# First mixer head of a decoder layer: three edits in the order of three engines

## The chip, the cores and the metric

The kernel runs on one core of one Trainium2 chip. The metric is the device time of one execution in microseconds; the kernel before has a median of 411.34 us over 3 runs (410.41 to 411.38).

## The reference

One decoder layer with layer norms behind each of its three parts, for x of 16 batches, 128 rows and 256 columns:

```python
x = _layernorm(x + _L0_attn_ref(x, ...), axis=-1)
x = _layernorm(x + _L0_xattn_ref(ctx_2048, ctx_2048, x, L0_xattn_ssm_kernel, L0_xattn_D, 8), axis=-1)
x = _layernorm(x + _L0_ffn_ref(x, ...), axis=-1)
```

The first part is attention with 16 heads in which only 32 chosen keys of each batch keep their values. The result, after its norm, is called x1 in the kernel. The second part, here called the mixer, multiplies the context with itself (k and v are both the context), convolves each product along the 256 positions with one filter per head, and weighs it with x1 as the query:

```python
kv = jnp.einsum('bhil,bhjl->bijhl', k_, v_)
...
y = jnp.fft.irfft(kv_f * kernel_f, n=fft_size)[..., :L]
out = y + kv * D[None, None, None, :, None]
out = jnp.einsum('bijhl,bhil->bjhl', out, q_)
```

It takes x1 reinterpreted: each mixer head h uses rows 8h to 8h+7 of every batch, so that head 0 already needs x1 of all 16 batches. The third part is a mixture of 16 experts with 2 chosen per row, beside one shared expert.

## The kernel before, in words

The kernel has a program of its own for each engine (TensorE, VectorE, ScalarE, GpSimd and the sync queue), written out by hand, and semaphores between them. Each engine works strictly in the order in which its program lists the instructions; a wait holds up everything listed behind it on that engine.

**Attention.** The function `step(b, j)` of each engine handles the steps b = 0 to 15, in a software pipeline: in step b TensorE weighs the values of batch b+1, projects batch b (`project`), and turns (transposes) the normalised row tile of batch b-2 (`turn_x1`, line 637). VectorE adds the residual and takes mean and variance of batch b (`layer1`, lines 971 to 982). GpSimd's `step` (line 1551) finishes the norm of batch b-1 (`norm`, four small instructions, lines 1497 to 1507) and adds the bias for batch b+1 (`residual`, line 1493). ScalarE's `step` (line 1328) copies the turned tile of batch b-3 from PSUM into x1q (`x1q_copy`, line 1318, two copies) and writes the row tile x1r of batch b-1 (`x1_out`, line 1310). The turned tiles of all batches pass through one PSUM tile, p_x: `turn_x1(b)` waits until batch b-1 has been copied out of it (line 640) and until the rows of batch b are written. `x1_out(b)` in turn waits until the turn of batch b-2 is done, since there are two row buffers.

**Seam.** After its 16 steps TensorE runs `turn_x1(14)`, `convolve(0, 0, 0)`, three waits for PSUM banks to be free, `turn_x1(15)` and `convolve(0, 1, 0)` (lines 667 to 687). ScalarE runs `x1_out(15)` and then the copies of batches 13, 14 and 15 (lines 1340 to 1343). GpSimd runs `norm(15)`, clears a small tile and enters the mixer.

**Mixer.** For each of 16 heads h, GpSimd forms the pair products in two parts (`multiply(h, f, j)`, f = 0 with one instruction at line 1542, f = 1 with two at lines 1545 and 1547), in a tile kv shared by all heads. TensorE convolves each part with a Toeplitz tile (`convolve`, three matmuls, lines 679 to 681): part 0 has 384 columns, part 1 has 192. VectorE multiplies the convolved parts with x1q (`products`, lines 1014 to 1021); it waits once, at line 1026, until x1q of all batches is there. ScalarE patches the wrapped shares, TensorE turns the products back while it sums them (`turn_back`, line 697), and VectorE, GpSimd and ScalarE add the residual and take the norm. In TensorE's order the convolutions of head h+1 stand ahead of `turn_back(h)`. `multiply(h, f)` waits until the same part of head h-1 has been convolved; `convolve(h, f)` waits for its pair product and until VectorE has used the same part of head h-1. For head 0 both products are made in the last two attention steps, 14 and 15, behind `residual` (lines 1560 to 1563).

**Transfers.** The sync queue stores each row tile of x1 to memory (line 445), then, per head, loads the context tile of head h+2 (line 452) and its Toeplitz tile (line 456), the x1 rows of a head (line 472) and one expert's weights (line 489). The first load of x1 rows waits until all 16 stores have landed. GpSimd's queue fills the buffer xsd with zeros from the tile `zeros`, which shares its memory with kv; `multiply(0, ...)` therefore waits for these transfers.

Of the kernel before, what the change touches and what calls it, by code (L numbers as in the profile page):

```python
# [14 lines left out]
B, S, D = 16, 128, 256  # L15
# [47 lines left out]
def decoder_layer(nc, x, constb, xT, ctxd, ker, skip, Wq, Wk, Wv, Wo, cols, rows, consts, gate, w13, w2, sw13, sw2, out):  # L63
    with ExitStack() as ctx:
# [6 lines left out]
        def sem(name):  # L71
            return ctx.enter_context(nc.semaphore(name))
# [237 lines left out]
        x1T_done = sem("x1T_done")  # L310
# [106 lines left out]
        def known(b):  # L417
            return isinstance(b, int)
# [117 lines left out]
        def _(pe):  # L536
# [100 lines left out]
            def turn_x1(b, j):  # L637
                pe.wait_ge(x1_ready, b + 1)
                if not (known(b) and b < 1):
                    pe.wait_ge(x1q_ready, b)  # L640
                for c in range(C):
                    last = pe.transpose(p_x[:, c, :], x1r[j][:, c * P:(c + 1) * P], ident)
                last.then_inc(x1T_done, 1)
# [9 lines left out]
            def step(b, j):  # L653
                if b + 1 < B:
                    weigh(b + 1, 1 - j)
                project(b, j)
                if b >= 2:
                    turn_x1(b - 2, j)
                if b + 2 < B:
                    turn_scores(b + 2, j)  # L660
                if b + 3 < B:
                    scores(b + 3, 1 - j)
                if b + 1 < B:
                    turn_attn(b + 1, 1 - j)
            for b in range(B):
                step(b, b % 2)
            turn_x1(B - 2, 0)


            def convolve(h, f, j):  # L670
                u = h * 2 + f
                pe.wait_ge(toe_in[j], 16 + 16 * (h // 2))
                pe.wait_ge(kv_made, u + 1)
                if h > 0:
                    pe.wait_ge(prod_done, u - 1)
                lo, n = SPLIT[f]
                k = [kv[:, c, lo:lo + n] for c in range(C)]
                o = [p_conv[f][:, c, 0:n] for c in range(C)]
                pe.matmul(o[0], toe[j][:, 0:P], k[0], start=True, stop=True)  # L679
                pe.matmul(o[1], toe[j][:, P:2 * P], k[0], start=True, stop=False)  # L680
                pe.matmul(o[1], toe[j][:, 0:P], k[1], start=False, stop=True).then_inc(conv_done, 1)  # L681
            convolve(0, 0, 0)
            pe.wait_ge(shifted_ready, B)
            pe.wait_ge(p_ready, B)
            pe.wait_ge(res_ready, B)
            turn_x1(B - 1, 1)
            convolve(0, 1, 0)


            def turn_back(h, j):  # L690
# [563 lines left out]
        def _(a):  # L1254
# [41 lines left out]
            def zero_share(b, j):  # L1296
                a.wait_ge(mx_ready, b + 1)
                a.activation(zero_e[j][:, :], mx[j][:, :], ACT.Exp, bias=half[:, 4:5]).then_inc(z_ready, 1)

            def exps(b, j):  # L1300
                a.wait_ge(t_done, b + 1)
                if not (known(b) and b < 1):
                    a.wait_ge(o_done, b)
                a.activation(probs[:, :, :], p_t[:, :, :], ACT.Exp).then_inc(p_ready, 1)  # L1304

            def attn_out(b, j):
                a.wait_ge(a_done, b + 1)
                a.copy(attnT[:, :, :], p_y[:, 0:256].rearrange("p (c s) -> p c s", c=C)).then_inc(aT_ready, 1)

            def x1_out(b, j):  # L1310
                a.wait_ge(shift1_ready, b + 1)
                if b >= 2:
                    a.wait_ge(x1_stored[j], (b - j) * 8)
                    a.wait_ge(x1T_done, b - 1)
                a.activation(x1r[j][:, :], res[j][:, :], ACT.Identity, bias=shift1[j][:, 0:1], scale=rstd[j][:, 0:1]
                             ).then_inc(x1_ready, 1)

            def x1q_copy(b):
                for lo, n in ((0, HEAD), (HEAD, WRAP - HEAD)):
                    last = a.copy(x1q[:, :, :, lo:lo + n, one(b)].rearrange("p h c i o -> p c h (i o)"),  # L1320
                                  p_x[:, :, :].rearrange("p c (h i) -> p c h i", i=HEAD)[:, :, :, 0:n])
                last.then_inc(x1q_ready, 1)
# [5 lines left out]
            def step(b, j):  # L1328
                attn_out(b, j)
                if b >= 3:  # L1330
                    a.wait_ge(x1T_done, b - 2)
                    x1q_copy(b - 3)
                if b >= 1:
                    x1_out(b - 1, 1 - j)
                if b + 2 < B:
                    zero_share(b + 2, j)
                    exps(b + 2, j)
            for b in range(B):
                step(b, b % 2)
            x1_out(B - 1, 1)  # L1340
            for b in range(B - 3, B):
                a.wait_ge(x1T_done, b + 1)
                x1q_copy(b)

# [121 lines left out]
        def _(g):  # L1466
# [16 lines left out]
            def blocks(b, j):  # L1483

                g.tensor_tensor(kbd[j][:, :, :, :],  # L1485
                                keyT[:, :, b * KEEP:(b + 1) * KEEP].rearrange("p c (o k) -> p c o k", o=1)
                                .to_broadcast([P, C, 8, KEEP]) if known(b) else
                                keyT[:, :, bass.ds(b * KEEP, KEEP)].rearrange("p c (o k) -> p c o k", o=1)
                                .to_broadcast([P, C, 8, KEEP]),
                                headmask.rearrange("p (c h k) -> p c h k", c=1, k=1).to_broadcast([P, C, 8, KEEP]),  # L1490
                                ALU.mult).then_inc(kbd_ready, 1)

            def residual(b, j):
                g.tensor_tensor(xbo[j][:, :], xall[:, one(b), 0:D].rearrange("p o d -> p (o d)"), rowb[:, 1, :],
                                ALU.add).then_inc(xbo_ready, 1)

            def norm(b, j):
                g.wait_ge(mv_ready, b + 1)
                g.tensor_tensor(vare[:, :], mv[j][:, 1:2], half[:, 0:1], ALU.add).then_inc(pool, 1)
                if b >= 1:  # L1500
                    g.wait_ge(shift1_ready, b)
                g.tensor_tensor(negmean[:, :], mv[j][:, 0:1], half[:, 2:3], ALU.mult).then_inc(pool, 1)
                g.wait_ge(pool, 2 * b + 1)
                g.tensor_tensor(rstd[j][:, :], vare[:, :], half[:, 1:2], ALU.pow).then_inc(rstd_ready, 1)
                g.wait_ge(pool, 2 * b + 2)
                g.wait_ge(rstd_ready, b + 1)
                g.tensor_tensor(shift1[j][:, :], negmean[:, :], rstd[j][:, :], ALU.mult).then_inc(shift1_ready, 1)
# [23 lines left out]
            def multiply(h, f, j):  # L1531
                u = h * 2 + f
                g.wait_ge(ctx_in[j], 16 + 16 * (h // 2))
                if not (known(h) and h < 1):
                    g.wait_ge(conv_done, u - 1)
                k, o = ctxr[j][:, :, :, :], kv
                kc, oc = (WRAP * B, C), (PAIRS, C)

                def part(ap, by, *dims):
                    return bass.AP(ap.tensor, ap.offset + by, [list(ap.ap[0]), *[list(d) for d in dims]])  # L1540
                if f == 0:
                    last = g.tensor_tensor(part(o, 0, oc, (HB, 3), (1, HB)), part(k, 0, kc, (0, 3), (1, HB)),  # L1542
                                           part(k, 0, kc, (B, 3), (1, HB)), ALU.mult)
                else:
                    g.tensor_tensor(part(o, 3 * HB, oc, (1, HB)), part(k, 0, kc, (1, HB)), part(k, 3 * B, kc, (1, HB)),
                                    ALU.mult)
                    last = g.tensor_tensor(part(o, 4 * HB, oc, (1, HB // 2)), part(k, 0, kc, (1, HB // 2)),
                                           part(k, 4 * B, kc, (1, HB // 2)), ALU.mult)
                last.then_inc(kv_made, 1)

            def step(b, j):
                if b + 3 < B:
                    g.wait_ge(s_done, b + 2)
                    blocks(b + 3, 1 - j)
                if b >= 1:
                    norm(b - 1, 1 - j)
                    if b + 1 < B:
                        g.wait_ge(res_ready, b)
                        residual(b + 1, 1 - j)
                if b >= B - 2:  # L1560

                    g.wait_ge(xsd_zeroed, 16 * RING)
                    multiply(0, b - (B - 2), 0)
            for b in range(B):
                step(b, b % 2)
            norm(B - 1, 1)
# [158 lines left out]
```

## Time and profile before

| | us |
|---|---|
| median of 3 runs | 411.34 (410.41 to 411.38) |
| the profiled execution, its own time | 408.59 |
| its span, first to last instruction | 406.8 |
| TensorE busy (matmuls) | 353.2 (87%) |
| TensorE loading weights | 259.5 (64%) |
| VectorE busy | 222.0 (55%) |
| GpSimd busy | 219.4 (54%) |
| ScalarE busy | 176.2 (43%) |
| mean granted TensorE clock | 0.968 of full |

All rows come from the one profiled execution. Times count from the first instruction of its span. In the rows PE is TensorE's matmuls, PEld its weight loads, DVE is VectorE, ACT ScalarE, POOL GpSimd and SPq the sync engine's queue; L642 is line 642 of the kernel. Names are those of memory tiles, so x1q appears as `roomy`, kv as `room`, and p_conv as `p_k` and `p_qs`. A bracket at the end of a row gives the idle time of that engine just before the instruction and what is inferred to have ended it. One fp32 matmul of the program shows as two or four records. The attention steps end near 113 us, the mixer runs from there to about 216 us.

### The profile page before, as it was taken

What the parts mean: (1) busy time and instruction counts of PE and PEld (TensorE: products, weight loads), DVE (VectorE), ACT (ScalarE), POOL (GpSimd) and SP (SyncE); (2) the same over time, 40 slices, a digit from 0 to 9 for tenths busy, and PEclk for the clock granted to TensorE, in tenths of its full rate; (3) what the DMA queues carried; (4) which work ended last, traced back from release to release, by engine and by line L of the source; (5) the groups of instructions that cost most, each with busy time, mean ns of one, the idle gap of its engine ahead of it and who ended that gap; (6) DMA issues with size and microseconds to landing.
All of it is one profiled execution on the core that took longest, in us unless ns stands there. A gap on an engine that the chain in (4) does not pass through costs nothing.

```text
span 406.8 us, 7050 instructions
## 1 busy us (share of the span) xinstructions
PE 353.2 (87%) x2129; PEld 259.5 (64%) x2129; DVE 222.0 (55%) x627; ACT 176.2 (43%) x497; POOL 219.4 (54%) x353
## 2 busy tenths in 40 slices
PE   1779889899958999999998999996999999997670
PEld 0265479799736878888886777763667667664220
DVE  6810359878717777887765342222455555553181
ACT  0213425666632344334462222221667776775043
POOL 3200187667646667766626977760344544554282
PEclk9999989999989999999996999998999999998997
DMA  8940049931134344443241489647988999872693
GB/s 246 366 123 2 0 170 363 366 136 40 34 100 103 110 118 127 122 119 97 79 87 37 112 245 247 211 156 85 176 157 179 177 169 157 199 143 79 200 330 105
DMA packets 88763, 61.76 MB, mean 152 GB/s; under 512 B 60328, under 2 KB 82136, under 8 KB 88728
## 3 DMA queue, kind: packets, MB, share of 16 engines
q1 hardware_dynamic: 80328, 35.34, 37.7%
q0 software_dynamic: 6736, 22.84, 18.2%
q10 hardware_dynamic: 1664, 3.15, 2.1%
q8 instruction: 18, 0.29, 0.3%
q14 instruction: 17, 0.14, 0.1%
HBM read 22.48 MB, written 26.24 MB: 120 GB/s over the span
## 4 chain that ended last, share of the span: by engine, by line
PE 60%; POOL 16%; DMA 10%; issue 6%; DVE 3%; SPq 2%; ACT 2%; ACTq 0%; POOLq 0%
PE p_t L840 8%; POOL xsd L1644 7%; PE p_o L697 7%; PE p_qs L818 6%; PE p_k L818 6%; PE p_k L679 3%; DMA x1d<-x1r 3%; PE p_k L681 3%; PE p_k L680 3%; PE p_qs L603 3%; DMA xall<-in_x_dram 3%; PE p_qs L828 2%; PE p_qs L634 2%; PE p_k L565 2%; PE p_o L619 2%
## 5 line engine op out<-in xcount | busy, mean ns | idle before, releaser
L1651 POOL DMA_INDIRECT ypd<-room,idw x47 | 45.1, 960 | 58.5 <-ACT room L1438 57.9
L840 PE MATMUL p_t<-roomy 88*128 x282 | 39.0, 274 | 1.5 <-ACT room L1438 1.5
L1644 POOL DMA_INDIRECT xsd<-w13room,pos x32 | 31.0, 968 | 9.7 <-issue 8.5
L1485 POOL TENSOR_TENSOR kbd<-shared_room,cst 128x512 f32<-128x512 f32 x16 | 16.7, 1049 | 30.2 <-ACT shared_room L1285 20.9
L1542 POOL TENSOR_TENSOR room<-ctxr 128x768 f32<-128x768 f32 x16 | 27.3, 1704 | 7.7 <-PE p_k L681 7.7
L840 PEld LDWEIGHTS p_t<-roomy 88*128 88x128 bf16 x282 | 26.7, 97 | 5.8 <-issue 2.2
L727 PE MATMUL p_qs<-sw13s,xp 128*128 128x352 bf16 x96 | 30.1, 324 | 0.0
L727 PE MATMUL p_k<-sw13s,xp 128*128 128x352 bf16 x96 | 30.1, 324 | 0.0
L818 PE MATMUL p_k<-w13room,xp 128*128 x144 | 26.3, 320 | 3.7 <-DMA xp<-xsd 3.3
L818 PE MATMUL p_qs<-w13room,xp 128*128 x138 | 25.4, 321 | 1.6 <-DMA xp<-xsd 0.9
L801 PE MATMUL p_o<-sw2s,shT 128*128 128x256 f32 (+1 forms) x96 | 24.3, 390 | 0.6 <-ACT shT L1414 0.6
L1135 DVE TENSOR_TENSOR sh<-probs,p_qs 128x352 f32<-128x352 f32 x16 | 8.3, 521 | 29.3 <-ACT probs L1394 29.3
L1357 ACT COPY x2T<-p_x 128x256 f32<-128x256 f32 x16 | 5.9, 372 | 41.8 <-PE p_x L706 41.8
L1438 ACT ACTIVATE room<-p_t,idw 128x256 f32<-128x256 f32 x47 | 22.3, 474 | 2.8 <-PE p_t L840 2.7
L818 PEld LDWEIGHTS p_k<-w13room,xp 128*128 128x128 bf16 x144 | 12.8, 98 | 13.8 <-issue 8.6
L1200 DVE TENSOR_TENSOR room<-room,p_k 128x176 f32<-128x176 f32 x24 | 8.1, 338 | 24.5 <-ACT room L1422 24.5
L801 PEld LDWEIGHTS p_o<-sw2s,shT 128*128 128x128 f32 (+1 forms) x96 | 18.3, 198 | 3.6 <-ACT shT L1414 0.9
L1210 DVE TENSOR_TENSOR roomy<-roomy 88x256 bf16<-88x256 f32 x47 | 19.8, 421 | 1.2 <-ACT roomy L1430 1.2
L818 PEld LDWEIGHTS p_qs<-w13room,xp 128*128 128x128 bf16 x138 | 12.4, 99 | 12.1 <-issue 7.2
L1200 DVE TENSOR_TENSOR room<-room,p_qs 128x176 f32<-128x176 f32 x23 | 7.8, 337 | 21.6 <-ACT room L1422 21.6
L1206 DVE TENSOR_TENSOR roomy<-p_qs,roomy 88x256 f32<-88x256 f32 x47 | 19.4, 413 | 0.1
L619 PE MATMUL p_o<-shared_room,probs 128*128 128x68 f32 x128 | 17.1, 278 | 2.0 <-ACT probs L1304 2.0
(246 smaller groups left out, 906.2 us busy)
## 6 DMA issues: line engine op xcount, KB each, us to landing
xsd<-room POOLq DMA_DIRECT2D x3, 2352.0 KB, 15.7
w13room<-ypd SPq DMA_DIRECT2D x16, 256.0 KB, 5.9
ctxr<-in_ctx_dram SPq DMA_DIRECT2D x16, 192.0 KB, 3.1
w13room<-in_w_dram SPq DMA_DIRECT2D x16, 176.0 KB, 3.2
xsd<-room POOLq DMA_DIRECT2D x1, 2156.0 KB, 27.7
w13room<-in_xT_dram ACTq DMA_DIRECT2D x4, 512.0 KB, 5.6
xall<-in_x_dram SPq DMA_DIRECT2D x4, 512.0 KB, 9.4
toe<-kerd SPq DMA_DIRECT2D x16, 128.0 KB, 3.2
```

The source lines that it names most:

```text
L619: last = pe.matmul(o_v[:, g, :, :], probs[:, g, :], vbd[:, one(b), g, :, :].rearrange("p o r d -> p (o r) d"), start=True, stop=True)
L697: last = pe.matmul(p_back[:, c * P:(c + 1) * P], shares(prod[j], c, s), ident, start=(s == 0), stop=(s == DIAG + TURNS - 1), is_transpose= ...
L727: last = pe.matmul((p_a, p_b)[k], xp[j][:, q * C + c, :], sw13s[:, c, k * SI:(k + 1) * SI], start=(q == 0 and c == 0), stop=(q == 2 and c ...
L801: last = pe.matmul(p_z, shT[0:n, k, :], sw2s[0:n, k, :], start=(k == 0), stop=(k == 2))
L818: last = pe.matmul(p_ab[k % 2], xp[k][:, q * C + c, :], w13s[:, c, bass.ds(e, 1), :].rearrange("p o n -> p (o n)"), start=(q == 0 and c == ...
L840: last = pe.matmul(p_ye, hp[j][:, q, k, :], w2s[:, bass.ds(e, 1), k, :].rearrange("p o n -> p (o n)"), start=(q == 0 and k == 0), stop=(q ...
L1206: v.tensor_tensor(hrest[k % 2][:, :, :], p_hid, hp[k][:, 0, :, :], ALU.subtract).then_inc(hrest_ready, 1)
L1210: v.tensor_tensor(hp[k][:, 2, :, :], hrest[k % 2][:, :, :], hp[k][:, 1, :, :], ALU.subtract).then_inc(hparts_ready, 1)
L1438: a.activation(ys[k][:, :], p_ye, ACT.Copy, scale=idw[:, t, 1:2]).then_inc(ys_ready, 1)
L1542: last = g.tensor_tensor(part(o, 0, oc, (HB, 3), (1, HB)), part(k, 0, kc, (0, 3), (1, HB)), part(k, 0, kc, (B, 3), (1, HB)), ALU.mult)
L1644: g.indirect_dma_start(xsd, bass.IndirectOffsetOnAxis(pos[:, n:n + 1], 0), parts32[:, b, :], None).then_inc(scattered[k], 16)
L1651: g.indirect_dma_start(ypd, bass.IndirectOffsetOnAxis(idw[:, t, 0:1].bitcast(U32), 0), ys[k][:, :], None).then_inc(ys_stored[k], 16)
```

## The change

Three engines get another order at the seam; no instruction is added or removed but one wait on ScalarE, and the output is the same.

- TensorE: `convolve(0, 0, 0)` moves ahead of `turn_x1(14)`, and `convolve(0, 1, 0)` ahead of `turn_x1(15)`, behind the three waits for PSUM banks.
- ScalarE: `x1q_copy(13)`, with a wait for the turn of batch 13, moves ahead of `x1_out(15)`.
- GpSimd: the two parts of the pair products of head 0 move from steps 14 and 15 to steps 13 and 14.

```diff
             for b in range(B):
                 step(b, b % 2)
-            turn_x1(B - 2, 0)
...
             convolve(0, 0, 0)
+            turn_x1(B - 2, 0)
             pe.wait_ge(shifted_ready, B)
             pe.wait_ge(p_ready, B)
             pe.wait_ge(res_ready, B)
+            convolve(0, 1, 0)
             turn_x1(B - 1, 1)
-            convolve(0, 1, 0)
...
             for b in range(B):
                 step(b, b % 2)
+            a.wait_ge(x1T_done, B - 2)
+            x1q_copy(B - 3)
             x1_out(B - 1, 1)
-            for b in range(B - 3, B):
+            for b in range(B - 2, B):
                 a.wait_ge(x1T_done, b + 1)
                 x1q_copy(b)
...
-                if b >= B - 2:
+                if b >= B - 3 and b < B - 1:
 
                     g.wait_ge(xsd_zeroed, 16 * RING)
-                    multiply(0, b - (B - 2), 0)
+                    multiply(0, b - (B - 3), 0)
```

## Rows read from the trace of the kernel before

**Rows 1.** The page, chain that ended last, share of the span by engine.

```profile
PE 60%; POOL 16%; DMA 10%; issue 6%; DVE 3%; SPq 2%; ACT 2%; ACTq 0%; POOLq 0%
```

**Rows 2.** Chain in order of time; start us, us, what.

```profile
117.69 0.80 PE p_k L679 x2
...
119.77 1.29 PE p_k L681 x2
...
128.96 0.65 PE p_k L679 x2
...
130.90 0.33 PE p_qs L679 x2
```

**Rows 3.** ScalarE timeline: start, length us, engine, line, what, [idle before <- releaser].

```profile
113.64 0.60 ACT L1315 ACTIVATE x1r<-res,shift,rstd 128x256 f32<-128x256 f32 x1 [0.95 <-POOL shift L1507]
115.85 0.60 ACT L1315 ACTIVATE x1r<-res,shift,rstd 128x256 f32<-128x256 f32 x1 [1.61 <-POOL shift L1507]
116.36 0.78 ACT L1320 COPY roomy<-p_x 128x256 f32<-128x256 f32 x2
117.72 0.81 ACT L1320 COPY roomy<-p_x 128x256 f32<-128x256 f32 x2 [0.59 <-PE p_x L642]
121.52 0.82 ACT L1320 COPY roomy<-p_x 128x256 f32<-128x256 f32 x2 [2.99 <-PE p_x L642]
```

**Rows 4.** TensorE's timeline, 101 to 128 us.

```profile
113.00 0.38 PE L642 MATMUL p_x<-cst,x1r 128*128 128x128 f32 x2
117.28 0.41 PE L642 MATMUL p_x<-cst,x1r 128*128 128x128 f32 x2 [3.90 <-ACT roomy L1320]
...
120.84 0.63 PE L642 MATMUL p_x<-cst,x1r 128*128 128x128 f32 x2
...
124.07 0.89 PE L679 MATMUL p_k<-room,toe 128*128 128x384 f32 x2 [1.56 <-POOL room L1547]
```

**Rows 5.** GpSimd's timeline, 101 to 128 us.

```profile
106.61 0.73 POOL L1494 TENSOR_TENSOR xbo<-xall,rowb 128x256 f32<-128x256 f32 x1
108.99 0.19 POOL L1499 TENSOR_TENSOR vare<-mv,half 128x1 f32<-128x1 f32 x1 [1.65 <-DVE mv L982]
...
112.45 0.19 POOL L1499 TENSOR_TENSOR vare<-mv,half 128x1 f32<-128x1 f32 x1
...
113.56 0.72 POOL L1545 TENSOR_TENSOR room<-ctxr 128x256 f32<-128x256 f32 x1
...
114.65 0.19 POOL L1499 TENSOR_TENSOR vare<-mv,half 128x1 f32<-128x1 f32 x1
...
121.20 1.70 POOL L1542 TENSOR_TENSOR room<-ctxr 128x768 f32<-128x768 f32 x1 [5.27 <-PE p_k L681]
...
126.39 1.71 POOL L1542 TENSOR_TENSOR room<-ctxr 128x768 f32<-128x768 f32 x1 [2.40 <-PE p_k L681]
```

**Rows 6.** VectorE's timeline, 101 to 128 us.

```profile
108.73 0.18 DVE L982 BATCH_NORM_AGGREGATE mv<-stats 128x2 f32<-128x6 f32 x1
...
114.17 0.18 DVE L982 BATCH_NORM_AGGREGATE mv<-stats 128x2 f32<-128x6 f32 x1
122.37 0.96 DVE L1014 TENSOR_TENSOR room<-p_k,roomy 128x768 f32<-128x768 f32 x1 [8.01 <-ACT roomy L1320]
123.24 0.68 DVE L1016 TENSOR_TENSOR room<-p_k,roomy 128x512 f32<-128x512 f32 x1
```

**Rows 7.** Windows: us, busy PE, PEld, DVE, ACT, POOL, granted clock, DMA, GB/s.

```profile
117.00:123.00 6.00, 5.23 (x16) 3.27 (x16) 0.63 (x1) 1.76 (x5) 1.80 (x2) 0.72 0.47 137
216.00:224.00 8.00, 6.92 (x40) 4.76 (x40) 5.45 (x19) 1.40 (x4) 7.20 (x3) 0.57 0.09 26
```

**Rows 8.** The same view for 80 us of the mixer.

```profile
126.00:206.00 80.00, 77.50 (x492) 65.42 (x491) 61.26 (x167) 31.94 (x113) 52.97 (x98) 1.00 0.42 112
```

**Rows 9.** Sync queue timeline, 101 to 135 us; landing of the context loads.

```profile
119.23 0.60 SPq L452 DMA_DIRECT2D ctxr<-in_ctx_dram  x1
...
DMA to landing us min/median/max: 2.4/3.1/3.7
```

## The prediction

> **What bounds the kernel now.** I read the page's chain first: TensorE carries most of it, GpSimd comes next [rows 1]. The change touches only the seam between the attention half and the mixer, so the next question is which wait ends last there. In the chain in order of time, the stretch from 115.85 to 124.07 us is not limited by throughput. ScalarE writes the last row tile of x1 at 115.85, and then the three copies into x1q, of batches 13, 14 and 15, start at 116.36, 117.72 and 121.52 [rows 3]. VectorE's first mixer product waits 8.0 us for the last of them and starts at 122.37 [rows 6]. Between the copies TensorE has to turn the row tiles: the turn of batch 14 starts at 117.28 after 3.9 us of idleness, the turn of batch 15 only at 120.84 [rows 4]. The 3.56 us between these two turns are filled by the first convolution of head 0, which stands between them in TensorE's order: from 117.69 to 121.06 by the chain, 3.37 us for its three matmuls, where the same three of a later head take 3 x 0.65 = 1.95 us [rows 2]. The reason for the slow ones is the granted clock: 0.72 on average over 117 to 123 us, so about (1 - 0.72) x 2 x 6 = 3.4 us at 1.2 instead of 2.4 GHz [rows 7].
>
> What comes after 124.07 hangs on it. The first convolution of head 1 starts 1.70 us after VectorE's first product (122.37 to 124.07) [rows 4, 6]. The trace names GpSimd as its releaser, but by the code it waits for the third pair product (121.20 + 1.70 = 122.90) [rows 5] and for the first prod_done, whose instruction begins at 123.24 and takes 0.68 us, so to 123.92 [rows 6]; GpSimd's later product ends nearby by coincidence. From there to 206 us TensorE is busy 77.5 of 80 us [rows 8], so the mixer inherits its start.
>
> **Part 1, pair products one step earlier.** GpSimd's residual for batch 14 ends at 106.61 + 0.73 = 107.34. The moved product of 1.70 us then ends at about 109.0, just where the next normalisation starts at 108.99, which had waited 1.65 us for VectorE [rows 5, 6]. So it falls into an idle gap, with 0 to 0.1 us to spare either way; if that cover were gone, only batch 13's rows would be late by as much, and batch 15's would not. The second product (from 113.56 to the next instruction's 114.65, so 1.1 us) moves to where the first was (it began 1.7 us before the normalisation at 112.45, so at about 110.8) and is over at about 111.9. Behind it, the normalisations of batches 14 and 15 lose their delay. Undisturbed, GpSimd starts 0.26 us after VectorE's mean and variance (108.73 to 108.99); for batch 15 that is 114.17 + 0.26 = 114.43 instead of 114.65 [rows 5, 6]. Gain 0.22 us, and the last rows then start at 115.63. The moved product's other waits, for its context tile and for the zeroing transfers, are for things that the trace has long finished; they cost nothing.
>
> **Part 2, batch 13 copied before the last rows.** The rows of batch 14 come about 0.2 us earlier too, at 113.43 instead of 113.64. A copy pair starts 0.51 us after such an activation and lasts 0.78 us (116.36 against 115.85) [rows 3], so it runs from 113.94 to 114.72, in the idle time that ScalarE has before the last rows at 115.63. The added wait is for the turn of batch 13, which TensorE began at 113.00 and had done by 113.4 [rows 4]; nothing is queued behind it that could go sooner. Cost 0.
>
> **Part 3, TensorE's order.** The first convolution now follows the turn of batch 13: about 113.3 to 115.3 at the full clock, where TensorE stood idle. Its inputs are there (pair product by 109.0). The turn of batch 14 follows at 115.3, its copy of batch 13 having ended at 114.72. The second convolution, 3 x 0.33 = 0.98 us [rows 2], ends by about 116.5. ScalarE writes the last rows at 115.63, copies batch 14 from 116.14 to 116.92, and 0.14 us later the turn of batch 15 can start, at 117.06. It takes over the place that the turn of batch 14 has now: 117.28 - 115.85 = 1.43 us behind the last rows. Its copy follows 0.44 us later (117.28 to 117.72), at 117.50, and the first product 0.85 us after that (121.52 to 122.37), at 118.35 [rows 3, 4, 6].
>
> The sum for VectorE's start is 122.37 - 118.35 = 4.02 us: 3.56 between the turns, 0.22 from GpSimd, 0.24 because the last turn is no longer slow (0.68 to its copy becomes 0.44). The first convolution of head 1 moves from 124.07 to 118.35 + 1.70 = 120.05.
>
> **What could be late next.** GpSimd's products of head 1 no longer wait until 121.20 [rows 5]: conv_done comes at 115.3, so they run from about 115.7 to 118.6, before 120.05. The sync queue moves by 0.22 us only, since it hangs on the store of the last rows. The context load for head 2 is issued at 119.23 - 0.22 = 119.01 and lands 3.1 us later (the median of these loads), at 122.1; with the longest landing of this load, 3.7 us, 122.7 [rows 9]. It is wanted 2.32 us after the convolution (124.07 to 126.39) [rows 4, 5], at 122.37. So it can be up to 0.3 us late, and the convolution that needs the product has 128.96 - 126.39 - 1.71 = 0.8 us in hand [rows 2, 5]. Cost 0 to 0.3; I take 0.
>
> **The clock term.** The changed order has a hole of its own: TensorE has little but the last turn to do from about 116.5 to 120.05. No row shows this very pattern. The nearest are the fall after the 3.9 us of idleness [rows 4, 7] and the one in 216 to 224 us, where work went on in pieces and the clock was low for (1 - 0.57) x 2 x 8 = 6.9 us [rows 7]. If the clock does not fall, the cost is 0; a stretch of 3.4 us wholly on work costs 1.7; one as long as the second, 3.4. I take a fall with part of it spent in the wait: TensorE's hole is about as long as before, so a stretch of 3.4 us of which some 0.8 us is idle, (3.4 - 0.8) / 2 = 1.3 us on the convolutions and turns of head 1.
>
> The Trainium skill (TensorE: Matmul & The Clock Gate, "What's actually happening") says that the throttled state is the default and recent activity releases it, and that the gate's watch does not restart with the kernel. By it the small turn in the hole is weak protection and the fall may come at other places from run to run; the trace agrees as far as [rows 7] show a fall without complete idleness. By the page alone both the forecast and the first rival stand.
>
> Net gain 4.02 - 1.3 = 2.7 us. The profiled execution took 408.59 us (span 406.8), the median of the runs is 411.34, which is 2.75 us above it. The edit does the same to both: 405.9 for such a profile, **408.6** for the median.
>
> **Rivals.**
> - The clock does not fall in the new hole: the whole 4.0 us stay, 407.3. For it: 3.3 us of convolution now precede the hole, and a turn lies in it. Against: the hole is hardly shorter than 3.9 us. 0.23.
> - The gain is taken back inside the mixer: VectorE and GpSimd are busy 61.3 and 53.0 of 80 us [rows 8], and the sync queue now issues the loads for heads 2 and 3 in one burst. If the second head pair starts at a transfer's time, all but the queue's 0.22 us plus its slack goes: 411.34 - 0.8 = 410.5. To decide, a landing must take over 3.4 + 0.8 + 2.7 = 6.9 us against at most 3.7 seen [rows 9]; or a loop of VectorE's products sets the pace. 0.13. This is also the case in which the reordering in effect does nothing that counts.
> - Slower: the clock stays low well into the mixer. Place: from 120.05 on, through the convolutions and turns of heads 1 to 3, which are TensorE's chain. Price: half of the time at 1.2 GHz. It decides beyond 2 x 4.02 = 8.0 us; at 11 us the result is 411.34 - 4.02 + 5.5 = 412.8. Against it: the longest low stretch here is 6.9 us, and TensorE is nearly fully busy from 124 us on at 1.00 [rows 7, 8]. 0.04.
>
> **How the numbers follow.** Forecast 0.60, rivals 0.23, 0.13, 0.04. A measurement of this kernel can tell about 0.3%, 1.2 us, from no change. The forecast and the first rival are faster by more than that (0.83), the second rival is within it (0.13), the third slower (0.04). The range goes from 406.8, the first rival's 407.3 less 0.5 for the spread of runs (410.41 to 411.38), to 410.3, where a long low stretch takes the forecast (4.02 - 3.4 = 0.6 gained would be 410.7, partly left out) or the second rival holds in part.
>
> **What would show it.** In the profile after: VectorE's first product (its line moves with the edit) at about 118.35 and waiting for the last x1q copy; a copy pair between 113.9 and 114.8; the first convolution from 113.3 with matmuls of full-clock length; turn of batch 15 near 117.1; GpSimd's normalisation of batch 15 at 114.43; head 1's convolution near 120.0; a granted clock below 1.00 somewhere in 118 to 125. The mixer's 80 us behind it should have the same length. Wrong would be: the first product later than 119, a mixer longer by over 1 us at full clock, or products of heads 2 and 3 waiting for loads.

## The result and the profile after

The changed kernel takes 407.09 us in the median of 20 runs (405.96 to 411.05), the kernel before 410.06 in 20 runs of its own beside them (408.46 to 413.31). The ratio is 0.9936, with a 95% interval of 0.9909 to 0.9963: 2.6 us faster by the ratio, 3.0 by the medians. The profiled execution of the changed kernel took 405.3 us of span, against 406.8 before.

These two spans must not be subtracted as if the difference were the gain. Here is VectorE's timeline of the changed kernel, with its last mean and variance of the attention half and its first mixer product:

```profile
115.77 0.18 DVE L980 BATCH_NORM_AGGREGATE mv<-stats 128x2 f32<-128x6 f32 x1
119.95 0.96 DVE L1012 TENSOR_TENSOR room<-p_k,roomy 128x768 f32<-128x768 f32 x1 [4.00 <-ACT roomy L1318]
```

The last mean and variance, which the edit does not reach, come at 115.77, where [rows 6] have 114.17: this execution was 1.60 us late before it reached the seam. The windows from 20 to 34 us say why. First the kernel before, then the changed kernel (busy TensorE, weight loads, VectorE, ScalarE, GpSimd, then the granted clock):

```profile
20.00:34.00 14.00, 11.51 (x51) 8.48 (x50) 2.82 (x7) 2.44 (x4) 0.00 (x0) 1.00 0.34 97
```

```profile
20.00:34.00 14.00, 11.51 (x46) 8.93 (x46) 2.67 (x7) 2.43 (x4) 0.00 (x0) 0.88 0.30 91
```

The clock fell on the gathering matmuls (line 565) in one execution and not in the other (8.83 us for them against 7.14): (1 - 0.88) x 2 x 14 = 3.4 us at 1.2 GHz, 1.7 us lost. So from here on every time is told from an **anchor**, the start of VectorE's mean and variance of batch 15. By it the wait for the last copy fell from 8.01 to 4.00 us and the first product moved from anchor + 8.20 to + 4.18, which is 4.02 us earlier.

ScalarE's timeline after the change, which answers to [rows 3]:

```profile
115.04 0.60 ACT L1313 ACTIVATE x1r<-res,shift,rstd 128x256 f32<-128x256 f32 x1 [0.76 <-POOL shift L1507]
115.55 0.78 ACT L1318 COPY roomy<-p_x 128x256 f32<-128x256 f32 x2
117.23 0.60 ACT L1313 ACTIVATE x1r<-res,shift,rstd 128x256 f32<-128x256 f32 x1 [0.90 <-POOL shift L1507]
117.73 0.79 ACT L1318 COPY roomy<-p_x 128x256 f32<-128x256 f32 x2
119.11 0.80 ACT L1318 COPY roomy<-p_x 128x256 f32<-128x256 f32 x2 [0.59 <-PE p_x L642]
```

The copy of batch 13 now lies between the rows of batch 14 and those of batch 15, and only two copies are left behind the last rows. Its wait is no added one: the loop that started with it lost the same wait, so the three engines run the same instructions and waits as before, in another order. TensorE's timeline, which answers to [rows 4]:

```profile
114.59 0.38 PE L642 MATMUL p_x<-cst,x1r 128*128 128x128 f32 x2
114.81 0.81 PE L676 MATMUL p_k<-room,toe 128*128 128x384 f32 x2
...
116.75 0.38 PE L642 MATMUL p_x<-cst,x1r 128*128 128x128 f32 x2
...
118.67 0.41 PE L642 MATMUL p_x<-cst,x1r 128*128 128x128 f32 x2 [0.56 <-ACT roomy L1318]
121.65 0.88 PE L676 MATMUL p_k<-room,toe 128*128 128x384 f32 x2 [2.57 <-DVE room L1014]
122.37 1.08 PE L677 MATMUL p_k<-room,toe 128*128 128x384 f32 x2
123.24 1.49 PE L678 MATMUL p_k<-room,toe 128*128 128x384 f32 x2
```

The first convolution starts right behind the turn of batch 13, with matmuls of 0.81 us. The last turn stands at anchor + 2.90 (118.67) instead of + 6.67, and head 1's convolution at + 5.88 instead of + 9.90. But that convolution meets the low clock: its matmuls grow from 0.88 to 1.49 us within it. In the chain in order of time, head 1's two convolutions and the turn back of head 0 are

```profile
121.65 0.88 PE p_k L676 x2
122.53 0.92 PE p_k L677 x2
123.45 1.28 PE p_k L678 x2
124.73 0.64 PE p_qs L676 x2
125.37 0.64 PE p_qs L677 x2
126.01 0.48 PE p_qs L678 x2
126.49 1.75 PE p_o L695 x16
```

so 4.84 us (121.65 to 126.49), against 3.15 at the full clock in the chain of the kernel before (124.07 to 127.22). The 1.69 us are the part of the 4.02 that was given back: GpSimd's first instruction behind the mixer starts at 215.92, anchor + 100.15, where it was 216.65, anchor + 102.48. That is 2.33 us earlier.

GpSimd's timeline, which answers to [rows 5]:

```profile
108.89 1.71 POOL L1542 TENSOR_TENSOR room<-ctxr 128x768 f32<-128x768 f32 x1
110.59 0.19 POOL L1499 TENSOR_TENSOR vare<-mv,half 128x1 f32<-128x1 f32 x1
...
116.03 0.19 POOL L1499 TENSOR_TENSOR vare<-mv,half 128x1 f32<-128x1 f32 x1 [1.03 <-DVE mv L980]
```

The moved product fills what was an idle gap of 1.65 us, and the last norm starts at anchor + 0.26 instead of + 0.48. The mixer behind the seam is as it was: TensorE busy 77.44 of 80 us where [rows 8] have 77.50.

### The profile page after: what moved, and what is told of

It reads as the page before. It is cut to its first block, busy times and chain, and to the rows that moved or that the text cites. A ratio compares the mean times of both kernels' runs of the same rounds, so it can differ in the third digit from the quotient of the medians.

```text
span 405.3 us, 7050 instructions
## 1 busy us (share of the span) xinstructions
PE 355.1 (88%) x2129; PEld 260.9 (64%) x2129; DVE 222.0 (55%) x627; ACT 176.0 (43%) x497; POOL 219.5 (54%) x353
## 3 DMA queue, kind: packets, MB, share of 16 engines
q10 hardware_dynamic: 1664, 3.15, 2.1%
## 4 chain that ended last, share of the span: by engine, by line
PE 62%; POOL 15%; DMA 9%; issue 6%; DVE 3%; ACT 2%; SPq 1%; ACTq 0%; POOLq 0%; DVEq 0%
PE p_t L838 8%; POOL xsd L1644 7%; PE p_o L695 7%; PE p_k L816 6%; PE p_qs L816 6%; PE p_k L676 3%; DMA x1d<-x1r 3%; PE p_qs L603 3%; PE p_k L678 3%; PE p_qs L634 3%; DMA xall<-in_x_dram 3%; PE p_qs L826 2%; PE p_k L677 2%; PE p_o L619 2%; PE p_k L565 2%
## 5 line engine op out<-in xcount | busy, mean ns | idle before, releaser
L816 PE MATMUL p_k<-w13room,xp 128*128 x144 | 27.2, 328 | 6.2 <-DMA xp<-xsd 5.8
L725 PE MATMUL p_k<-sw13s,xp 128*128 128x352 bf16 x96 | 28.9, 313 | 0.0
L725 PE MATMUL p_qs<-sw13s,xp 128*128 128x352 bf16 x96 | 28.9, 313 | 0.0
L826 PE MATMUL p_qs<-cst,room 128*88 128x128 f32 x94 | 18.2, 276 | 0.8 <-DVE roomy L1204 0.7
L603 PE MATMUL p_qs<-kbd,w13room 128*128 128x256 f32 x64 | 17.4, 397 | 1.4 <-issue 1.4
```

What stands on the lines that cost most here:

```text
L603: last = pe.matmul(p_s[:, c * 256:(c + 1) * 256], qall[:, c, b * S:(b + 1) * S], kbd[j][:, c, :, :], start=True, stop=True)
L725: last = pe.matmul((p_a, p_b)[k], xp[j][:, q * C + c, :], sw13s[:, c, k * SI:(k + 1) * SI], start=(q == 0 and c == 0), stop=(q == 2 and c ...
L816: last = pe.matmul(p_ab[k % 2], xp[k][:, q * C + c, :], w13s[:, c, bass.ds(e, 1), :].rearrange("p o n -> p (o n)"), start=(q == 0 and c == ...
L826: last = pe.transpose(p_hid[:, k, :], hid[j][:, k * KI:(k + 1) * KI], ident)
```

## The experiments

Each run gives one profile, and most also a ratio to the kernel before. The offsets in the table are times from the anchor to the start of ScalarE's rows of batch 15, of TensorE's turn of batch 15, of VectorE's first product, of head 1's first convolution, of the turn back of head 0 and of GpSimd's first instruction behind the mixer, all in the profile of that run. The last column is the granted clock around the seam. Where it fell, the mean over 117 to 129 us was 0.86; in the kernel before the slow matmuls are those of head 0's first convolution, in the others those of head 1. Where it stayed, it was 1.00 over 112 to 117 and over 117 to 129.

| kernel | last rows | turn 15 | first product | head 1 conv. | turn back, head 0 | behind the mixer | clock |
|---|---|---|---|---|---|---|---|
| before | 1.68 | 6.67 | 8.20 | 9.90 | 12.88 | 102.48 | fell (0.86, 117 to 129) |
| before, second profile | 1.68 | 6.76 | 8.25 | 9.95 | 12.93 | 102.56 | fell (0.86, 117 to 129) |
| before, third profile | 1.68 | 6.71 | 8.23 | 9.93 | 12.91 | 102.50 | fell (0.86, 117 to 129) |
| changed | 1.46 | 2.90 | 4.18 | 5.88 | 10.55 | 100.15 | fell (0.86, 117 to 129) |
| changed, second profile | 1.46 | 2.89 | 4.17 | 5.88 | 8.86 | 98.46 | stayed 1.00 |
| changed, third profile | 1.46 | 2.90 | 4.18 | 5.88 | 10.55 | 100.16 | fell (0.86, 117 to 129) |
| GpSimd's part undone | 1.68 | 3.12 | 4.40 | 6.10 | 10.78 | 100.37 | fell (0.86, 117 to 129) |
| ScalarE's part undone | 1.46 | 4.30 | 5.58 | 7.28 | 10.27 | 99.87 | stayed 1.00 |
| TensorE's part undone | 1.46 | 2.89 | 4.19 | 5.89 | 8.88 | 98.49 | stayed 1.00 |
| ScalarE's part alone | 1.71 | 3.14 | 4.44 | 6.14 | 9.12 | 98.77 | stayed 1.00 |
| second convolution last | 1.45 | 2.89 | 4.17 | 5.87 | 8.86 | 98.46 | stayed 1.00 |
| changed, hole filled | 1.46 | 2.90 | 4.19 | 5.89 | 8.88 | 98.49 | stayed 1.00 |
| before, hole filled | 1.70 | 5.31 | 6.58 | 8.28 | 11.26 | 100.87 | stayed 1.00 |
| turns in two tiles | 1.46 | 2.20 | 3.50 | 5.20 | 8.18 | 97.78 | stayed 1.00 |

**The changed kernel again.** Expected: 

> The changed kernel again, as the base of this set. Times are told from an anchor, VectorE's mean and variance of batch 15 (its last of the attention), because the profiles start with different offsets: the kernel before has the first mixer product at anchor + 8.20 and head 1's first convolution at + 9.90; after the change they stood at + 4.18 and + 5.88, and the clock fell on the convolutions of head 1. My theory: the same offsets again within 0.1 us, a low clock of about 3.4 us somewhere near head 1 with a start that differs from run to run, and a time about 2.7 us below the kernel before. Rival (the gain came from other places, by luck of one run): the ratio is nearer to 1 than 0.997.

Measured: ratio 0.9908 (0.9871 to 0.9946), median 406.74; product at + 4.17. The clock did not fall this time, and TensorE's timeline shows the same order with the full-clock matmuls:

```profile
121.71 0.88 PE L676 MATMUL p_k<-room,toe 128*128 128x384 f32 x2 [2.58 <-DVE room L1014]
122.43 0.81 PE L677 MATMUL p_k<-room,toe 128*128 128x384 f32 x2
123.07 0.81 PE L678 MATMUL p_k<-room,toe 128*128 128x384 f32 x2
```

So the schedule up to head 1 repeats to 0.01 us and the fall, which was expected here too, does not: the same program is 4.02 us earlier behind the mixer in one execution and 2.33 in another.

**ScalarE's part undone.**

```diff
-            a.wait_ge(x1T_done, B - 2)
-            x1q_copy(B - 3)
             x1_out(B - 1, 1)
-            for b in range(B - 2, B):
+            for b in range(B - 3, B):
```

Expected: 

> ScalarE's part undone: batch 13 copied behind the last rows, TensorE and GpSimd as changed. My theory (the two turns of x1 and their copies are the chain): last rows at anchor + 1.46, copies of 13, 14 and 15 one behind the other, each with a turn between, so the turn of batch 15 at + 4.3 and the first product at + 5.6, 1.4 us later than in the changed kernel. Rival (TensorE's order alone carries the gain, the copy is hidden anyway): first product at + 4.2 and the same time as changed.

Measured: ratio 0.9971 (0.9934 to 1.0009), which alone would not tell it from no change; the rows do. Three copies lie behind the last rows, and the product starts at 119.78, anchor + 5.58:

```profile
115.66 0.60 ACT L1313 ACTIVATE x1r<-res,shift,rstd 128x256 f32<-128x256 f32 x1 [1.60 <-POOL shift L1505]
116.17 0.78 ACT L1318 COPY roomy<-p_x 128x256 f32<-128x256 f32 x2
117.54 0.81 ACT L1318 COPY roomy<-p_x 128x256 f32<-128x256 f32 x2 [0.59 <-PE p_x L642]
118.94 0.81 ACT L1318 COPY roomy<-p_x 128x256 f32<-128x256 f32 x2 [0.59 <-PE p_x L642]
```

The early copy is worth 1.40 us (5.58 - 4.18) on top of TensorE's order. The rival, by which it was hidden anyway, falls. The clock stayed up, although TensorE waits as long before head 1 as in the changed kernel:

```profile
121.48 0.88 PE L676 MATMUL p_k<-room,toe 128*128 128x384 f32 x2 [2.58 <-DVE room L1014]
```

**TensorE's part undone.**

```diff
-            convolve(0, 0, 0)
             turn_x1(B - 2, 0)
+            convolve(0, 0, 0)
...
-            convolve(0, 1, 0)
             turn_x1(B - 1, 1)
+            convolve(0, 1, 0)
```

Expected: 

> TensorE's part undone: turn 14, first convolution, turn 15, second convolution as before, ScalarE and GpSimd as changed. Worked out from the rows: the copy of batch 13 ends at anchor + 0.56, turn 14 at + 0.7, convolution + 0.9 to + 2.9, turn 15 at + 2.9 as in the changed kernel, first product at + 4.2: so no loss at all, and the second convolution fills TensorE until + 4.1, which leaves a hole of 1.8 instead of 3 us before head 1. If the clock then stays up, this is up to 1.7 us faster than the changed kernel; if it falls all the same, equal. Rival (the split of the first convolution around the turns carries the gain): first product at + 6 to + 8 and a time near the kernel before.

Measured: ratio 0.9874 (0.9814 to 0.9935), median 405.90 beside 406.74 of the changed kernel in the same set; the intervals overlap, so no more can be said than that nothing is lost. The product is at + 4.19. TensorE's timeline:

```profile
119.33 0.41 PE L642 MATMUL p_x<-cst,x1r 128*128 128x128 f32 x2 [1.49 <-ACT roomy L1318]
119.58 0.81 PE L676 MATMUL p_k<-room,toe 128*128 128x384 f32 x2
120.22 0.81 PE L677 MATMUL p_k<-room,toe 128*128 128x384 f32 x2
120.87 0.81 PE L678 MATMUL p_k<-room,toe 128*128 128x384 f32 x2
121.53 0.41 PE L642 MATMUL p_x<-cst,x1r 128*128 128x128 f32 x2
...
124.53 0.88 PE L676 MATMUL p_k<-room,toe 128*128 128x384 f32 x2 [1.61 <-DVE room L1014]
```

With its anchor at 118.64, turn 14 goes at + 0.69, as soon as batch 13 is copied, and the convolution ends by + 2.9, just when the copy of batch 14 lets turn 15 go. In the old TensorE order, too, the convolution between the turns fits into the time that ScalarE needs for the last rows and one copy. The second convolution fills the time behind turn 15, and the longest wait of TensorE is 1.61 us.

**GpSimd's part undone.**

```diff
-                if b >= B - 3 and b < B - 1:
+                if b >= B - 2:
...
-                    multiply(0, b - (B - 3), 0)
+                    multiply(0, b - (B - 2), 0)
```

Expected: 

> GpSimd's part undone: pair products in steps 14 and 15, the rest as changed. My theory: only the 0.22 us by which the norm of batch 15 is held up come back: GpSimd's norm of batch 15 at anchor + 0.48 instead of + 0.26, first product at + 4.4 instead of + 4.18. Rival (the earlier products let the convolution start): first product later than + 4.6.

Measured, in one profile: product at + 4.40 and the norm of batch 15 at + 0.48, the 0.22 us and no more.

**ScalarE's part alone**, on the kernel before:

```diff
+            a.wait_ge(x1T_done, B - 2)
+            x1q_copy(B - 3)
             x1_out(B - 1, 1)
-            for b in range(B - 3, B):
+            for b in range(B - 2, B):
```

Expected: 

> The kernel before with ScalarE's part of the change alone: batch 13 copied ahead of the last rows, TensorE's order and GpSimd's steps as before. Theory (that early copy lets turn 14 and the first convolution run while the last rows are being made, whatever TensorE's order): copy of batch 13 from anchor - 0.02 to + 0.76, turn 14 at + 0.9, first convolution + 1.1 to + 3.1, turn 15 at + 3.1, first product at + 4.4, 3.8 of the 4.0 us; a hole of 1.6 us before head 1, clock up, turn back of head 0 at + 9.1, time about 3.5 us below the kernel before. Rival (TensorE's part is needed after all once GpSimd's is undone): first product at + 5.5 or later.

Measured: ratio 0.9917 (0.9879 to 0.9954), medians 407.11 against 410.66. The product is at + 4.44:

```profile
118.56 0.18 DVE L980 BATCH_NORM_AGGREGATE mv<-stats 128x2 f32<-128x6 f32 x1
123.00 0.96 DVE L1012 TENSOR_TENSOR room<-p_k,roomy 128x768 f32<-128x768 f32 x1 [4.25 <-ACT roomy L1318]
```

This one moved copy gives 3.76 of the 4.02 us (8.20 to 4.44), and the clock stayed up in its one profile. Its span of 408.1 us looks like no gain; it is again the start of the execution, with the anchor at 118.56.

**Clock against order: the hole of the kernel before filled.** The kernel before, with five matmuls nobody reads:

```diff
             for b in range(B):
                 step(b, b % 2)
+            for _ in range(5):
+                pe.matmul(p_y[:, 0:384], ident, cst[:, 0:384], start=True, stop=True)
             turn_x1(B - 2, 0)
```

Expected: 

> The kernel before with five unread matmuls of 384 columns behind the turn of batch 13, in TensorE's 3.9 us of idleness. They end at about anchor + 2.5, before the turn of batch 14 at + 3.1. It parts order from clock: theory, the first convolution takes 1.95 instead of 3.37 us and the first product moves from anchor + 8.20 to about + 6.6, 1.4 to 1.7 us of the 4.02; the rest needs the new order. Time 1.4 to 1.7 us below the kernel before. Rival (the clock is the whole gain): first product near + 4.2. Rival (the clock falls anyway): + 8.2.

Measured: ratio 0.9962 (0.9927 to 0.9998), product at 120.98 with the anchor at 114.40, so + 6.58. TensorE's timeline:

```profile
113.44 3.39 PE L668 MATMUL p_y<-cst 128*128 128x384 f32 x10
117.52 0.41 PE L642 MATMUL p_x<-cst,x1r 128*128 128x128 f32 x2 [0.69 <-ACT roomy L1322]
117.77 0.81 PE L681 MATMUL p_k<-room,toe 128*128 128x384 f32 x2
118.42 0.81 PE L682 MATMUL p_k<-room,toe 128*128 128x384 f32 x2
119.06 0.81 PE L683 MATMUL p_k<-room,toe 128*128 128x384 f32 x2
```

With the idleness filled, the convolution of the old order runs at the full clock: 1.62 us of the old 8.20 were the clock. The other 2.40 (6.58 to 4.18) come from the new order. Behind the mixer the 2.33 us of the changed kernel's first profile are therefore 2.40 of order, and 1.62 of low clock removed at head 0 against 1.69 of low clock added at head 1.

**The new hole filled.** The changed kernel with four such matmuls behind `turn_x1(B - 1, 1)`, the loop as above with `range(4)`. Expected: 

> The changed kernel with four matmuls of 384 columns that nobody reads (identity by a constant tile, into a PSUM tile free at that time) behind the turn of batch 15, so that TensorE has no hole before head 1. They take 4 x 0.65 = 2.6 us from about anchor + 3.1 to + 5.7, before head 1's convolution at + 5.88. Theory (the low clock took 1.69 us of the 4.02 us back): granted clock 1.00 from anchor to + 15, convolutions of head 1 3.15 us as in the kernel before instead of 4.84, turn back of head 0 at about anchor + 9.1 instead of + 10.7, time 1.0 to 1.7 us below the changed kernel. Rival (the fall doesn't depend on that hole): convolutions as slow as before the filling, and the time equal.

Measured: ratio 0.9884 (0.9844 to 0.9923). TensorE and the granted clock of 118 to 130 us:

```profile
120.42 2.75 PE L687 MATMUL p_y<-cst 128*128 128x384 f32 x8
123.17 0.88 PE L676 MATMUL p_k<-room,toe 128*128 128x384 f32 x2
```

```profile
118.00:130.00 12.00, 11.43 (x55) 8.01 (x54) 6.00 (x11) 3.18 (x11) 6.88 (x12) 1.00 0.54 149
```

The turn back of head 0 is at + 8.88, 1.67 us before its place in the first profile of the changed kernel. One profile where the clock stayed up is weak evidence by itself, since the changed kernel did the same once in three; the times do not part the two.

**Only the second convolution put back** behind the last turn (the first stays early). Expected: 

> The changed kernel with only the second convolution put back behind the turn of batch 15. Theory: turn 15, its copy and the first product unchanged (anchor + 2.9 and + 4.18), the second convolution from + 3.1 to + 4.1, done before VectorE needs it at + 5.7, and the hole before head 1 shrinks to 1.8 us. If the hole is what lowers the clock, this gains like the filled kernel, 1.0 to 1.7 us over the changed one; rival: the clock falls all the same, equal time.

Measured: ratio 0.9912 (0.9876 to 0.9947), product + 4.17, turn back at + 8.86, clock at 1.00. It is as good as the filled kernel in the offsets and needs no added work. The foretold 1.0 to 1.7 us over the changed kernel are there only against its profiles with the fall; in the times they do not show (ratio 0.9912 beside 0.9936 and 0.9908).

**Two more profiles of the kernel before and one of the changed kernel.** Expected of the first: 

> The kernel before, once more with a profile, to see how often its 3.9 us of TensorE idleness lower the clock on the first convolution. Theory (a chance of the run, likely with so long a hole): offsets + 3.1 for turn 14, and low clock from about + 3 on, first product at + 8.2 again; if the clock stays up this time, + 6.8. Rival (tied to the code): exactly + 8.2 each time.

Of the second: 

> As the look before: first product at anchor + 8.2 with the fall, + 6.8 without it, and a value between where the fall comes early or late.

Of the third: 

> The changed kernel once more, to see how often the clock falls on the convolutions of head 1 (it did in one of two profiles, and in one with GpSimd's part undone, whose hole is the same). First product at + 4.18 in any case; turn back of head 0 at + 8.9 without the fall, + 10.0 to + 10.7 with it. Rival (tied to the code): + 10.6 each time, or + 8.9 each time with the fall of the first profile an exception.

Measured: the clock of the kernel before fell both times, with products at + 8.25 and + 8.23, so nothing here excludes the rival by which that fall is tied to the code; the clock of the changed kernel fell too, with the turn back at + 10.55. Windows of the kernel before in its third profile, then of the changed kernel:

```profile
117.00:129.00 12.00, 8.62 (x32) 5.84 (x33) 3.66 (x6) 3.44 (x10) 4.17 (x6) 0.86 0.44 122
```

```profile
117.00:129.00 12.00, 8.87 (x41) 6.79 (x40) 5.60 (x10) 3.17 (x11) 5.90 (x8) 0.86 0.49 132
```

In all, the clock fell in three profiles of three of the kernel before. With the orders of TensorE and ScalarE of the changed kernel, whether with GpSimd's part or without, it fell in three of four. It did not fall in the four profiles with the early copy in which the second convolution follows the last turn, nor in the filled kernels and the one with three copies behind the last rows. The wait before head 1 alone does not part them, since the last has the same 2.6 us. What differs there is the time in which TensorE has no convolution: 3.5 us in the changed kernel (118.11 to 121.65, the turn of batch 15 alone lies in it), 2.9 with the three copies (118.54 to 121.48). With one profile for most, this is a tendency and not a rate, and that the place of the second convolution decides the fall is not shown.

**A PSUM tile for each of the last two turns.** On the kernel with the second convolution put back:

```diff
+        p_last = p_y[:, 0:C * S].rearrange("p (c s) -> p c s", c=C)
...
-                if not (known(b) and b < 1):
+                if 1 <= b < B - 1:
                     pe.wait_ge(x1q_ready, b)
...
-                    last = pe.transpose(p_x[:, c, :], x1r[j][:, c * P:(c + 1) * P], ident)
+                    last = pe.transpose((p_last if b == B - 1 else p_x)[:, c, :], x1r[j][:, c * P:(c + 1) * P], ident)
```

and the copy of batch 15 reads `p_last`. Expected: 

> The kernel with only the second convolution put back behind the last turn, and in addition the turn of batch 15 goes into a PSUM tile of its own (the first 256 columns of p_y, which is free by then), so it needn't wait for the copy of batch 14. Theory (the chain now is last rows, copy 14, turn 15, copy 15, product, because two turns share one PSUM tile): turn 15 at anchor + 2.1 instead of + 2.9, its copy directly behind the one of batch 14 at + 2.7 instead of + 3.34, first product at + 3.6 instead of + 4.17, head 1's convolution at + 5.3 instead of + 5.87; time 0.6 us lower, not to be told apart by the clock on the wall. Rival (VectorE or a transfer sets the start): offsets of product and convolution unchanged.

Measured: ratio 0.9885 (0.9840 to 0.9929), median 405.09 us. ScalarE's and VectorE's timelines:

```profile
117.80 0.80 ACT L1319 COPY roomy<-p_x 128x256 f32<-128x256 f32 x2
118.48 0.81 ACT L1319 COPY roomy<-p_y 128x256 f32<-128x256 f32 x2
```

```profile
115.83 0.18 DVE L981 BATCH_NORM_AGGREGATE mv<-stats 128x2 f32<-128x6 f32 x1
119.33 0.96 DVE L1013 TENSOR_TENSOR room<-p_k,roomy 128x768 f32<-128x768 f32 x1 [3.31 <-ACT roomy L1319]
```

The two last copies follow each other without a turn between, and the product starts at + 3.50, 0.68 us earlier than in the changed kernel. In the ratios its interval overlaps with that of the changed kernel, so these 0.68 us are shown by the rows of one profile and not by the times.

## Why the prediction was right

**The forecast held**: 2.7 us of gain foretold, 2.6 by the ratio and 3.0 by the medians; 408.6 us foretold, 407.1 measured, within the range of 406.8 to 410.3. Of the 1.5 us between, 1.3 are the kernel before, which came out at 410.06 in the larger set of runs instead of 411.34. That the gain came so near 2.7 is in part luck: the profiles of the changed kernel give 2.33 or 4.02 us at the seam and never 2.7, so the median depends on how often the clock falls, for which the prediction had no rate.

**The sum for VectorE's start** was right to the last digit: 4.02 us foretold, 4.02 measured from the anchor (8.20 to 4.18). Each station lies where it was put, in time from the anchor of [rows 6] at 114.17: last rows + 1.46, turn 15 foretold + 2.89 and measured + 2.90, product + 4.18 both, head 1's convolution + 5.88 both. The 1.70 us between product and convolution held within 0.01 in all 14 profiles, which confirms that the releaser named in [rows 4] was a coincidence: GpSimd's product for head 1 now ends at about 120.1, long before the convolution at 121.65, and the distance is the same.

**Part 1** was right: no cost in step 13, 0.22 us gained, and 0.22 lost again when undone.

**Parts 2 and 3 were right in the sum and wrong in where they put the gain.** "Cost 0" for the early copy is true, but the text gives the 3.56 us between the turns to TensorE's order. That step was wrong: with TensorE's part undone the product stays at + 4.19, and with ScalarE's part alone, 3.76 of 4.02 us are there. The idle time that the change uses is opened by the early copy. Once it is made, turn 14 and the convolution of 1.95 us fit between + 0.7 and + 2.9 in the old order as well. Beside ScalarE's and GpSimd's parts TensorE's order adds nothing to the start of the product (+ 4.18 with it, + 4.19 without); without ScalarE's part it reaches + 5.58. Nor are the 3.56 us all order: with the hole of the kernel before filled, turns 14 and 15 stand 2.19 us apart (+ 3.12 to + 5.31), so 1.37 of them were the low clock, as the 0.24 of the slow last turn were. The prediction never worked out the change with one part left away, and so did not see that two of its parts buy the same idle time.

**What could be late next** came close, as foretold, and was not late: the context load for head 2 is issued at 120.67 in the second profile of the changed kernel and lands 3.1 us later, at 123.8, and the product that needs it starts at 124.03; the trace names the convolution, not the load, as what it waited for.

```profile
124.03 1.71 POOL L1542 TENSOR_TENSOR room<-ctxr 128x768 f32<-128x768 f32 x1 [3.91 <-PE p_k L678]
```

**The clock term** had the right mechanism. Its size was 1.3 us against 1.69 in the profiles where the clock fell and 0 where it did not. The supposed 0.8 us of the low stretch in the wait were not there: it began about 1.2 us after TensorE was back at work (the second matmul pair is the first to be slow), and in the profile with GpSimd's part undone on the first pair (1.45 us), with the same loss of 1.7 us. The forecast and its first rival both occurred, with the same program: one of three profiles of the changed kernel kept all of the 4.0 us. The sentence on the Trainium skill (TensorE: Matmul & The Clock Gate, "What's actually happening"), that the gate does not restart with the kernel, pointed that way, and here the traces agree as far as they go: equal schedules to 0.01 us, unequal falls.

**The rivals.** A loss inside the mixer did not occur: from the turn back of head 0 to GpSimd's first instruction behind the mixer it is 89.6 us in all 14 profiles (102.48 - 12.88, 100.15 - 10.55, and so on; the largest is 89.65). The 0.8 us that this rival left of the gain was not worked out: the queue's 0.22 and the 0.8 us in hand would make 1.0. Nothing in the forecast hangs on it. The long low stretch did not occur either; every fall at the seam was 3.4 us long, (1 - 0.86) x 2 x 12.

**What stays open.** Between the end of the mixer and the end of the span the three profiles of the changed kernel took 189.4, 191.6 and 190.8 us, those of the kernel before 190.2, 190.9 and 190.1. The 0.8 us by which the first pair of profiles differs there lies within this spread, and its cause was not sought. The falls behind the mixer shift with the edit as well: the granted clock of 216 to 232 us is 0.79 in all three profiles of the kernel before and 1.00, 0.91 and 1.00 in the changed kernel, that of 260 to 300 us 0.96 in all three before and 0.91 in all three after. How often the clock falls in each order would need many more profiles.

## What to carry to other kernels

Where two engines hand a buffer back and forth, as the turns and copies here, first ask which instruction could go while the other engine still waits, and cost each part of a change alone and left away: two edits that use the same idle time do not add up. Compare profiles from the last event that the edit cannot reach, since the spans of two executions differ by more than such a gain. And look at what the freed time leaves behind on TensorE: by the tendency above, where a small piece of work is put may cost or save the 1.7 us of a low clock.

## What was not expected of the hardware

The spread of the runs of one kernel, 406 to 411 us for the changed one, goes with TensorE's clock, and the fall at the seam explains at most 1.7 us of it. In the 20 runs of the changed kernel the mean granted clock over the span is 0.965 to 0.967 for the four fastest (406.0 to 406.3 us) and 0.949 to 0.954 for the four slowest (410.3 to 411.1). The anchor itself lies anywhere between 114.1 and 118.6 us, in steps that follow falls in two earlier places: the gather from 20 to 34 us, and the first attention steps, where ScalarE's part alone had a mean clock of 0.63 and the kernel before 0.88:

```profile
50.00:64.00 14.00, 11.09 (x41) 9.15 (x40) 5.51 (x11) 3.69 (x8) 8.90 (x9) 0.63 0.45 160
```

That is (1 - 0.63) x 2 x 14 = 10.4 us at half the clock in one execution, against 3.4 in the other. A change worth 4 us in the rows can so look like a loss in a pair of spans.
